# A six-layer transformer tower: embedding moved into the global layer's steps, output stores moved into the last FFN

**Trace summary.** The page is one execution under the profiler, slowest core; times in us unless marked ns, Lnnn a source line. Parts: engine busy times, 40 slices in busy tenths (PEclk is TensorE's granted clock), DMA queues, the critical chain, the costliest instruction groups (busy, mean ns, idle before and its releaser), DMA issues.

```text
span 3419.3 us, 84646 instructions
## 1 busy us (share of the span) xinstructions
PE 3247.9 (95%) x27712; PEld 2769.8 (81%) x27712; DVE 2693.8 (79%) x8031; ACT 2179.4 (64%) x6535; POOL 1778.0 (52%) x1088
## 2 busy tenths in 40 slices
PE   3999998899999999999999999999999999999997
PEld 2777777788888888888888888888888888888886
DVE  6786878878787878788787778787887878787874
ACT  2565656767676767666666766676676757676763
POOL 5221124655566555656555665546565556655550
PEclk9999999999999999999999999999999999999998
DMA  4000011000011000100000100001000001100001
GB/s 114 4 5 6 3 35 47 1 1 0 7 36 39 2 0 0 43 14 27 1 0 11 33 31 10 1 0 42 15 27 1 0 6 36 39 2 0 0 0 50
DMA packets 45094, 58.72 MB, mean 17 GB/s; under 512 B 15632, under 2 KB 32012, under 8 KB 44696
## 3 DMA queue, kind: packets, MB, share of 16 engines
q1 hardware_dynamic: 43288, 51.11, 4.7%
q0 software_dynamic: 1536, 4.20, 0.4%
HBM read 51.10 MB, written 4.19 MB: 16 GB/s over the span
## 4 chain that ended last, share of the span: by engine, by line
PE 72%; DVE 12%; issue 8%; ACT 6%; DMA 0%; DVEq 0%; POOL 0%; ACTq 0%; POOLq 0%; SPq 0%
PE S L584 10%; PE A L470 8%; PE A L472 7%; PE A L471 7%; PE A L645 6%; PE T L490 4%; PE S L517 4%; PE T L542 4%; PE O L562 4%; PE S L633 2%; PE O L567 2%; PE S L635 2%; PE S L634 2%; DVE t L1247 2%; ACT Pr L915 2%
## 5 line engine op out<-in xcount | busy, mean ns | idle before, releaser
L1553 POOL TENSOR_TENSOR qr<-qr,t 128x512 f32<-128x512 f32 x448 | 599.7, 1339 | 950.9 <-DVE t L1247 950.9
L915 ACT ACTIVATE Pr<-Pr,nm 128x128 f32<-128x128 f32 x1536 | 594.6, 389 | 269.3 <-DVE nm L1186 269.3
L470 PE MATMUL A<-Wh,xsh 128*128 128x512 f32 x1344 | 580.3, 432 | 6.0 <-DVE xT L1347 6.0
L471 PE MATMUL A<-Wl,xsh 128*128 128x512 f32 x1344 | 533.0, 397 | 0.0
L472 PE MATMUL A<-Wh,xsl 128*128 128x512 f32 x1344 | 532.6, 396 | 0.0
L1562 POOL TENSOR_TENSOR rn<-ssq,minus_half 128x32 f32<-128x32 f32 x96 | 520.7, 5424 | 0.0
L1574 POOL TENSOR_TENSOR qr<-qr,rn 128x512 f32<-128x512 f32 x384 | 447.5, 1195 | 7.5
L1186 DVE CUSTOM_DVE_ANT_0 Pr<-S,mk 128x128 f32<-128x128 f32 x1920 | 424.9, 285 | 24.1 <-issue 23.7
L584 PE MATMUL S<-OT,Wo 128*128 128x256 f32 x1792 | 416.1, 380 | 7.8 <-DVE G L1308 7.0
L925 ACT ACTIVATE PT<-T 128x512 f32<-128x512 f32 x480 | 263.8, 598 | 219.1 <-PE T L542 217.7
L1247 DVE TENSOR_TENSOR t<-raw,tab 128x512 f32<-128x512 f32 x448 | 399.6, 892 | 0.0
(11 more groups left out here) (149 smaller groups left out, 7790.0 us busy)
## 6 DMA issues: line engine op xcount, KB each, us to landing
Wraw<-in_l_wqkv SPq DMA_DIRECT2D x72, 256.0 KB, 2.9
W1raw<-in_l_w SPq DMA_DIRECT2D x6, 1408.0 KB, 5.8
Wo<-in_l_wo SPq DMA_DIRECT2D x6, 1024.0 KB, 5.4
W<-in_l_w SPq DMA_DIRECT2D x6, 640.0 KB
kept<-hT SPq DMA_DIRECT2D x8, 256.0 KB, 2.5
qr<-kept SPq DMA_DIRECT2D x1, 2048.0 KB, 8.6
tab<-in_tab_l SPq DMA_DIRECT2D x6, 256.0 KB, 3.4
Wraw<-in_wq SPq DMA_DIRECT2D x4, 256.0 KB, 5.7
```

The lines of the kernel that those rows point to most:

```text
L470: mm(ps[:, :], xsh[:, k, toks], Wh[:, k, kind, cols], start=(k == 0 and b.q.kind == "L"), stop=False)
L471: mm(ps[:, :], xsh[:, k, toks], Wl[:, k, kind, cols], start=False, stop=False)
L915: last = f(x, x, ACT.Exp, bias=nm[:, u % 2, i:i + 1], scale=-1.0, accum_out=rs[:, u % 2, i:i + 1])
L1553: p.tensor_tensor(chunk(slot), chunk(slot), t2[:, slot % 2, :], ALU.add).then_inc(g_add, 1)
```

**Starting point.**

| | before |
|---|---|
| time, median of 3 | 3420.56 us (3419.97 to 3421.07) |
| profiled execution: time, span | 3421.15 us, 3419.3 us |
| PE busy | 3247.9 us (95%) |
| DVE busy | 2693.8 us (79%) |
| ACT busy | 2179.4 us (64%) |
| POOL busy | 1778.0 us (52%) |
| PE busy in the first three of 40 slices, tenths | 3 9 9 |
| PE busy in the last of 40 slices, tenths | 7 |

**Reference program.**

```python
mask = (mask_u < keep).astype(weight.dtype) / keep          # keep = 0.9
h = jnp.take(weight * mask, x, axis=0)                      # 8 x 256 x 256
h = h + attn(_layernorm(h), W_Q, b_Q, W_K, b_K, W_V, b_V, W_O, b_O)   # causal, rotary
y = _layernorm(h)
for i in range(6):
    y = attn_layer(shift_tokens(y), Wqkv[i], q_scale[i], k_scale[i], Wo[i]) + y   # window 64
    y = ffn_layer(shift_tokens(y), ln_g[i], ln_b[i], W1[i], b1[i], W2[i], b2[i]) + y
return h + y
```

**Change tried.** Ahead of the first step only sequence 0 is embedded. Sequence s + 1 is masked, centred, normalised, transposed and copied inside the step that projects sequence s of the global layer (`embeds`), from one pair of buffers `gwb`, `gub` in place of buffers for all sequences; GpSimd gathers sequence s + 2 late in that step. The inverse root is one `pow` on GpSimd in place of eleven VectorE operations. The first four weight pieces are cut ahead of the first step, in order of arrival, the other two at its head. Sequences 0 to 6 are restored and stored inside the step that holds the last FFN (`closing`), with four `yb` buffers in place of two; sequence 7 is left for the end. The loop over the global steps is unrolled. The diff, cut to its core (repeated `if` lines and the removed loops are left out):

```diff
+        def embeds(b):
+            return b.q is not None and b.q.kind == "G" and b.q.seq < SEQS - 1
+        def closing(b):
+            return b.q is None and b.a is None and b.f is not None
 # TensorE
+            def restore(s):
+                pe.wait_ge(v_y, s + 1)
+                pe.wait_ge(a_y, least(s - 1))
+                for t in range(TT):
+                    for k in range(KD):
+                        last = nc.tensor.transpose(T[s % 2][:, t * DIM + k * P:t * DIM + (k + 1) * P],
+                                                   yb[s % 4][:, k, t * P:(t + 1) * P], idf[:, :])
+                last.then_inc(pe_y, 1)
+            def embed(s):
+                pe.wait_ge(v_emb, 4 * s + 2)
+                ps = take("T0", a_e, s + 1)
...
+            def turn_norm(s):
+                pe.wait_ge(v_norm, s + 1)
+                ps = take("T1", a_n, s + 1)
...
 # TensorE, global_step
                 values(b, 2)
+                if embeds(b):
+                    embed(b.q.seq + 1)
+                    turn_norm(b.q.seq + 1)
                 project(b, 8)
 # TensorE, local_step
+                    if closing(b):
+                        restore(0)
                     ln_turn(b)
+                    if closing(b):
+                        restore(1)
...
                     ln_spread(b)
+                if closing(b):
+                    restore(2)
+                    restore(3)
...
                     up(b, 3)
+                if closing(b):
+                    restore(4)
...
                     up(b, 4)
+                if closing(b):
+                    restore(5)
...
                     up(b, 5)
+                if closing(b):
+                    restore(6)
...
                     project(b, 11)
+                if embeds(b):
+                    embed(b.q.seq + 1)
+                    turn_norm(b.q.seq + 1)
 # ScalarE
+            def embed_squares(s):
+                act.wait_ge(v_emb, 4 * s + 4)
+                act.wait_ge(a_esq, s)
+                for t in range(TT):
+                    last = f(sq[:, 1, t * DIM:(t + 1) * DIM], gub[:, t, :], ACT.Square, accum_out=esq[:, t:t + 1])
+                last.then_inc(a_esq, 1)
 # ScalarE, take_input of a global stage
+                    act.wait_ge(a_n, b.n_q + 1)
 # ScalarE, global_step
                 evac_chunk(b, 3)
+                if embeds(b):
+                    embed_squares(b.q.seq + 1)
                 evac_chunk(b, 4)
...
                 evac_chunk(b, 7)
+                if embeds(b):
+                    keep_embedded(b.q.seq + 1)
+                    keep_norm(b.q.seq + 1)
                 evac_chunk(b, 8)
 # ScalarE, before the first step
+            cut_qkv(0, 0)
+            cut_qkv(0, 1)
+            embed_squares(0)
+            keep_embedded(0)
+            cut_qkv(0, 2)
+            cut_qkv(0, 3)
+            keep_norm(0)
             bodies(act, body)
+            restore(SEQS - 1)
 # VectorE
+            def embed_centred(s):
+                dve.wait_ge(gathered, 64 * (s + 1))
+                v.tensor_scalar(gub[:, :, :], gub[:, :, :], KEEP, ..., ALU.is_lt, ALU.mult).then_inc(v_emb, 1)
+                v.tensor_tensor(gwb[:, :, :], gwb[:, :, :], gub[:, :, :], ALU.mult).then_inc(v_emb, 1)
+                v.tensor_reduce(esum[:, :], gwb[:, :, :], axis=AX.X, op=ALU.add).then_inc(v_emb, 1)
+                v.scalar_tensor_tensor(gub[:, :, :], esum..., -1.0 / DIM, gwb[:, :, :], ALU.mult, ALU.add)
...
+            def embed_normalised(s):
+                dve.wait_ge(g_eroot, s + 1)
+                v.tensor_tensor(gub[:, :, :], gub[:, :, :], ery..., ALU.mult).then_inc(v_norm, 1)
 # VectorE, global_step
                 evac_k(b, 0)
+                if embeds(b) and b.f:
+                    embed_centred(b.q.seq + 1)
                 maxima(b, 0)
...
                 scale_p(b, 0)
+                if embeds(b) and b.f is None:
+                    embed_centred(b.q.seq + 1)
...
                 evac_o(b, 0)
+                if embeds(b):
+                    embed_variance(b.q.seq + 1)
...
                 maxima(b, 2)
+                if embeds(b):
+                    embed_normalised(b.q.seq + 1)
 # VectorE, local_step: restores 0 to 3 ahead of centre(b), 4 to 6 behind normal_rest(b)
 # GpSimd
+            def gather(s):
+                pool.wait_ge(pe_e, s)
+                pool.wait_ge(pe_n, s)
+                for t in range(TT):
+                    i = s * TT + t
+                    for table, to in ((emb_w, gwb), (emb_u, gub)):
+                        p.indirect_dma_start(out=to[:, t, :], ...).then_inc(gathered, 16)
+            def embed_root(s):
+                pool.wait_ge(v_root, s + 1)
+                p.tensor_tensor(ery[:, :], evar[:, :], minus_half..., ALU.pow).then_inc(g_eroot, 1)
 # GpSimd, body
+                if b.a is None and embeds(b):
+                    gather(b.q.seq + 1)
                 if start and b.a is None:
-                    for x in later:
+                    for x in later[4:]:
                         cut_qkv(*x)
...
                     add_turned(b, 7)
+                if embeds(b) and b.q.seq + 2 < SEQS:
+                    gather(b.q.seq + 2)
 # GpSimd, before the first step
+            gather(0)
+            cut_qkv(0, 0)
             pool.wait_ge(zeroed, 6)
+            embed_root(0)
+            for i in range(1, 4):
+                cut_qkv(0, i)
             bodies(pool, body)
```

More of the change, by code:

```diff
@@ L51 @@
 UP_BANK = (2, 1, 0, 2, 2, 2)
-N_NEWTON = 11
 N_LN = 4
@@ L132, in tower_kernel @@
         with ExitStack() as before_stack:
-            gu = before_stack.enter_context(nc.sbuf_tensor("gu", [P, SEQS * TT, DIM], f32))
+            gwb = before_stack.enter_context(nc.sbuf_tensor("gwb", [P, TT, DIM], f32))
         W1h = sb("W1h", [P, KD, W1N], f32r)
@@ L189, in tower_kernel @@
         xnh = sb("xnh", [P, KD, SEQ], f32r)
+        with ExitStack() as before_stack:
+            gub = before_stack.enter_context(nc.sbuf_tensor("gub", [P, TT, DIM], f32))
         xnl = sb("xnl", [P, KD, SEQ], f32r)
[L193 to L197, removed]
+        esum = sb("esum", [P, TT])
+        esq = sb("esq", [P, TT])
+        ery = sb("ery", [P, TT])
         evar = sb("evar", [P, TT])
@@ L203, in tower_kernel @@
         bias_raw = sq[0:LOW + 6, 0, :]
-        yb = [xf, V[:, 1, 0:KD * SEQ].rearrange("p (k q) -> p k q", k=KD)]
-        yo = [sqF, OT[:, 0:KD, :]]
+        yb = [V[:, i % 2, (i // 2) * 512:(i // 2 + 1) * 512].rearrange("p (k q) -> p k q", k=KD) for i in range(4)]
+        yo = [t2[:, e, :].rearrange("p (t c) -> p t c", t=TT) for e in range(2)]
         S = ctx.enter_context(nc.psum_tensor("S", [P, 3, 512], f32))
@@ L222, in tower_kernel @@
         s_const, s_ids = sem("const"), sem("ids")
-        gathered = [sem("gathered0"), sem("gathered1")]
+        gathered = sem("gathered")
         stored = [sem("stored0"), sem("stored1")]
@@ L249, in tower_kernel @@
         g_wl, g_w1l = sem("g_wl"), sem("g_w1l")
-        g_root, g_rn = sem("g_root"), sem("g_rn")
+        g_root, g_rn, g_eroot = sem("g_root"), sem("g_rn"), sem("g_eroot")
         g_add, g_rot = sem("g_add"), sem("g_rot")
@@ L309, in bodies @@
             g(2, 1, 0)
-            with eng.Fori(3, SEQS - 1) as s:
+            for s in range(3, SEQS):
                 g(s, s - 1, s - 2)
-            g(SEQS - 1, SEQS - 2, SEQS - 3)
             l(0, 0, "G")
@@ L648, in down @@
                     last.then_inc(pe_w2, 1)
+            def restore(s):
[9 more added lines that the diff above has]
+                ps = take("T0", a_e, s + 1)
+                for k in range(KD):
+                    for t in range(TT):
+                        last = nc.tensor.transpose(ps[:, k * SEQ + t * P:k * SEQ + (t + 1) * P],
+                                                   gwb[:, t, k * P:(k + 1) * P], idf[:, :])
+                last.then_inc(pe_e, 1)
+            def turn_norm(s):
+                pe.wait_ge(v_norm, s + 1)
+                ps = take("T1", a_n, s + 1)
+                for k in range(KD):
+                    for t in range(TT):
+                        last = nc.tensor.transpose(ps[:, k * SEQ + t * P:k * SEQ + (t + 1) * P],
+                                                   gub[:, t, k * P:(k + 1) * P], idf[:, :])
+                last.then_inc(pe_n, 1)
             def body(b):
@@ L656, in body @@
                     held["T0"] = held["T1"] = [(a_pt, part(b, 0, 0))]
+                if b.q and (b.a is None or b.a.kind == "G"):
+                    n = b.n_q + 1 if b.q.kind == "G" else SEQS
+                    turned = held["T0"] if b.a else []
+                    held["T0"], held["T1"] = turned + [(a_e, n)], turned + [(a_n, n)]
                 if b.a is None or b.a.kind == "L":
@@ L784, in _ @@
             pe.wait_ge(zeroed, 6)
[L785 to L808, removed]
+            held["T0"] = held["T1"] = []
+            embed(0)
+            turn_norm(0)
             pe.wait_ge(v_bias, 2)
```

(140 more changed lines are left out.)

**Estimate beforehand.** It took PE (busy 35.7 of 40 us) and DVE (37.0) as nearly full in a global step, so little embedding work would hide. Start -38, global steps +16 and end -9 sum to -31 us: 3390 us, 8 in 10 between 3374 and 3404.

**After the run.** The edit saved 1.1% of the run time.

The kernel takes 3382.52 us (median of four, 3377.73 to 3386.61) against 3420.82 us (3419.97 to 3422.84): ratio 0.9887, 95% interval 0.987 to 0.9904, so 38.3 us or 1.1% faster. The four times after lie 9 us apart, those before 3.

What follows compares the result with a forecast made beforehand.

Steps and rivals of the forecast that it cites:

- the start: Ahead of the second step: cuts end near 36 us, first step moves up about 45, some 7 given back; gain about 38.
- the global steps: Six more global-layer steps each take an embedding in, little of it hidden: 2.7 us on each, 16 us in all.
- the end: After the last FFN addition: one restore and store instead of eight, about 5.4 us instead of 14.4; gain 9 us.
- The strongest way to a slower kernel: Global steps: late gathers hold the maxima by 8 us in each of six, giving 3430 us; slower had chance 0.02.

**Why the prediction was right, and which term was mis-sized.**

The prediction was 3390 us with a range of 3374 to 3404; the kernel took 3382.52 us. It forecast -38 us at the start, +16 us in the global steps and -9 us at the end; the trace shows -40.7, +5.6 and -11.1 us, and +6.7 us in the windowed layers, which it had not named. The global steps came out 10.4 us cheaper than forecast, and these 6.7 us hid most of that, so how close the sum came is in part luck.

**The main cause is the start.** The kernel works in steps, each from one sequence's input copy to the next one's, and the second step begins at 57.12 us instead of 97.83, which is 40.7 us, more than the whole measured gain of 38.3. With the weight pieces cut at the head of the first step again, and only that undone, the second step starts at 66.53 us: 31.3 us come from embedding one sequence instead of eight ahead of the first step (with a shorter inverse root, which no run separates), 9.4 us from cutting four pieces ahead of it. The prediction's reasoning (cuts done near 36 us, 45 us earlier, some 7 us given back inside the first step) was right: the cuts ended at 35.43 us, and the first step, from its input to the next one's, grew from 27.52 to 34.28 us.

**The end was right.** With all eight restores put back behind the last FFN the kernel took 3393.76 us, 11.2 us more than the changed kernel. The 9 us of the prediction were the serial restores alone, which fell from 14.4 to 4.75 us. The last FFN's second product is 1.7 us shorter as well (5.42 us instead of 7.10, at a granted clock of 1.00 instead of 0.76), but it is so with the restores put back too. What raised the clock there is open, and no term of the forecast stands for it.

**The mis-sized term is the price of the embedding in a global step.** The prediction said that little of 3.2 us of VectorE passes and the transposes would hide, since DVE was busy for 37.0 of 40 us, and put 2.7 us on each step, 16 us in all. That stretch was a busy part of a step. Over a whole one DVE was busy for 44.53 of 59.56 us. Without any embedding and with the loop over the global steps unrolled, a steady step (the third to the seventh are alike) takes 58.84 us; with the gathers and transposes alone 59.70; with the passes too 60.12. So a steady step pays 1.28 us, 0.86 for gathers, transposes and copies and 0.42 for the passes. Only the second step pays what was put on each, or more: 57.05 us without an embedding, 57.60 with its transposes, 60.51 with the passes, 3.46 us in all. There the masking and centring, about 2.5 us, stand between other passes of a VectorE that has no gap. The sum over the stage is 9.4 us (420.5 us against 411.0 in the kernel before with the global loop unrolled).

**A part of the change that was not costed paid 3.9 us of that back.** Unrolling the loop over the global steps, done alone in the kernel before, shortened the stage from 414.9 to 411.0 us. 9.4 minus 3.9 gives the 5.6 us that the trace shows.

**The windowed layers took 6.7 us more, though the change does not touch their work.** They took 2756.4 us before, 2763.1 after and 2744.4 in the kernel before with the global loop unrolled. Of the 6.7 us, 2.1 lie in the three steps that follow a jump back of the loop over layers 1 to 4, 2.8 in the repeated inner steps of these layers, the rest is scattered. Where the programs of VectorE and PE stand moves both. With 68 further VectorE instructions in an idle stretch at the start, the inner steps took 57.61 us instead of 57.73. With 193 further PE instructions besides, waits that were already over, the steps behind the jump back took 62.5 to 62.8 us instead of 64 to 66. With both, the windowed layers took 2750.6 us, less than before the change, and the changed kernel 3369.22 us instead of 3382.52. In the kernel after, PE waited behind the first jump back 3.13 us for its own next instruction and ran the next twelve matmuls in 4.41 us instead of 2.75, at a granted clock of 0.91 over 20 us, so in part at the lower of its two levels, 1.2 GHz; with both programs moved neither is there, and the clock is 1.00. The kernel before had a wait of this kind too, 3.06 us of PE for VectorE, and a granted clock of 0.83 over the 20 us around it.

The Trainium skill, "Runtime: NRT & Kernel Launch", section "Instruction fetch mechanics", says that a taken branch to code outside the engine's current window has to wait for the fetch of it. The waits for nothing but issue behind the jump back agree with it: VectorE's branch and its next instruction lie 3.94 us apart before and 4.11 us after. PE's branches have no record, only its waits (3.13 us after). That some places of the program pay on PE and others do not is this case's finding. The 0.12 us of an inner step was not traced to a wait.

The strongest way to a slower kernel, a gather that lands late and holds the maxima by 8 us a step, did not come: the steady global steps take 60.12 us, 0.56 us more than before.

**What to carry to other kernels.**

A loop that prepares everything ahead of the first step is worth taking apart when the first step needs one item only: the gain is read from the input of the second step, 40.7 us here, and the price from whole steps, 0.56 us each, not from a busy stretch of one. When a change adds or removes many instructions ahead of a loop, compare the loop's own steps before and after: if untouched steps move, above all those behind a jump back, a few idle instructions in front show whether the program's place is the cause (13.3 us here, a third of the whole gain). An experiment that shortens the program carries this into its time as well, so read it by stages, and read each stage's granted clock: in one run here a step grew by 4.1 us at a granted clock of 0.58 in its first 8 us, and no run shows whether that came from what was tried. A wait that the profile puts down to issue is not always one: look whether what the instruction reads had been written.

**What the runs showed that was not expected.**

- The windowed layers, up to their last input, took 2744.4 to 2766.9 us in profiles of kernels in which their work is the same. Behind the layer loop's jump back VectorE waited 2.84 to 5.75 us and PE up to 3.66 us with no other cause in the profile than their next instruction.
- Unrolling one loop of four iterations, with no other change, made the kernel 17.1 us faster: 0.7 us in each steady global step and, in the profile, 12.1 us in the windowed layers behind them.
- VectorE operations with two SBUF inputs, 0.69 us when alone, took 13.10 us beside six weight cuts on GpSimd and 5.74 us beside two, each ending about half a microsecond behind the last cut. The Trainium skill, "SBUF — State Buffer", section "SBUF: two separate sides", says that the two engines hold a shared pair of ports exclusively, for a whole instruction. That VectorE gets nowhere while a cut runs agrees with it; the 13.10 us last over six cuts in a row. But beside the six cuts of the kernel before one took 2.28 us, and beside three of the kernel after (18.05 us on) one took 2.85 us: both ended half a microsecond behind the cut that ran when they started. What decides whether VectorE gets in between two cuts is open.
